# Attention stage of a two-layer kernel: how six PSUM banks are shared between maxima and scores

## The chip, the core and the metric

The kernel runs on one core of a Trainium2 chip. The metric is the device time of one execution in microseconds (us). The engines are called PE (TensorE), DVE (VectorE), ACT (ScalarE), POOL (GpSimd) and SP (SyncE, which only issues transfers here). PEld is PE's weight load, which can overlap a matmul. PSUM is the memory that PE writes: eight banks of 128 partitions by 512 float32.

## The reference

Four blocks in a row on a sequence of 2048 rows of 128: an attention, a mixture of experts, a chunked attention with a second mixture. The change lies in the last layer, in an attention with four heads of 32 columns over all 2048 rows, without a mask:

```
for head h in 0..3:
    s = q[h] @ k[h].T / sqrt(32)          # 2048 x 2048
    p = exp(s - rowmax(s))
    out[h] = (p @ v[h]) / rowsum(p)
```

The kernel takes the row maxima first, in a pass of their own, and then computes the scores again in transposed form (keys on the partitions), with the negated maximum as two more rows of the contraction, so that the exponential needs no bias.

## The kernel before, in words

The four-head stage works on 16 tiles of 128 queries (`shared_tile`, one version on each engine, `over_tiles`). Within a tile, PE walks over 16 slots; slot t stands for 128 keys. In slot t, PE issues in this order:

- the score matmul of slot t (`scores_t`, L1858): 128 keys by 4 heads x 128 queries, 512 columns, one bank. Below it is called S.
- the maximum matmul (`maximum`, L1848): 128 queries by 512 keys of one head. Below it is called M. There are 16 per tile. They run ahead: from slot 9 of tile i on they belong to tile i + 2, before that to tile i + 1. In tile 0 the first seven slots have two each. Tiles 14 (from slot 9 on) and 15 have none.
- four transposes of queries at slot 6, of the maxima at slot 11, of the output of the tile before at slot 14.
- in some slots a preparation (`PREP`): eight small matmuls or four transposes for the blocks before and after. Tiles 1 to 4, 6, 8, 10, 12 and 14 have one at slot 2; tiles 5, 7, 9, 11 and 13 have one at slot 9.
- at the end of slots 3, 8 and 14 two rounds of weighing (`weigh`, L1870 and L1877): up to three tiles of probabilities times values in three column groups, and a matmul with ones on a sum of these probabilities in the fourth, into bank 6. The rounds at slot 3 are rounds 4 and 5 of the tile before. Two rounds in a row are called the burst.

DVE reduces each bank of maxima to one column (`maximum`, L1005), cuts the finished maximum into two float32r parts at slot 8 (`cut_maximum`, L1012 to L1016), and adds the last pair of probability tiles of the tile before at slot 1 (`last_sum`, L1022). Round 5 needs that sum. It also has the query tile (L1044) and a division (L1038) at slot 3. ACT computes the exponentials (`probabilities`, L1395) and copies turned queries and maxima back (`queries` L1375, `maxima` L1379, the query tile L1409 and L1410 ahead of a tile's exponentials, `sums` L1402). POOL adds the probability tiles of each round (`whole_sum`, L693 for the first two, L698 for the third).

Every engine takes its own instructions in written order; between engines there are only semaphores. The banks before: maxima alternate between banks 0 and 1; scores go round banks 2 to 5, and one exponential reads two neighbouring banks at once (1024 columns) and raises `p_whole`. So the wait of M number n is for reduction n - 2:

```
if not (first and u < 2):
    pe.wait_ge(mx_read, i * MU + u - 1)
```

and PE's wait for a score bank stands at even slots only, for the pair two pairs before. Bank 6 collects the output, bank 7 serves transposes and preparations.

Of the kernel before, what the change touches and what calls it, by code (L numbers as in the profile page):

```python
# [6 lines left out]
P = 128  # L7
# [34 lines left out]
HM = 4  # L42
# [12 lines left out]
ROUND_SLOT = (8, 8, 14, 14, 19, 19)  # L55
MU = HM * T // 512
PREP = {(1, 2): ("s1", 0), (2, 2): ("s1", 1), (3, 2): ("s1", 2), (4, 2): ("s1", 3),
# [116 lines left out]
def bass_recurrent_two_layers(nc, A, out):  # L174
# [4 lines left out]
    with ExitStack() as ctx:  # L179
# [220 lines left out]
        def bank(n):  # L400
            return ps[:, n, :]
# [123 lines left out]
        def _(pool):  # L525
# [159 lines left out]
            def whole_sum(i, p, first):  # L685

                tiles = PIECES[p]
                o = sp[:, p % SUM_RING, :]
                held = lambda t: pm[:, t // 2 % HELD, t % 2 * HM * P:(t % 2 + 1) * HM * P]
                if not (first and p < SUM_RING):  # L690
                    pool.wait_ge(round_done, i * NR + p - SUM_RING + 1)
                pool.wait_ge(p_whole, i * PAIRS + tiles[1] // 2 + 1)
                ins = pool.tensor_tensor(o, held(tiles[0]), held(tiles[1]), ALU.add)  # L693
                if len(tiles) == 3:
                    ins.then_inc(sum_step, 1)
                    pool.wait_ge(sum_step, i * (POOL_PIECES - 1) + p)
                    pool.wait_ge(p_whole, i * PAIRS + tiles[2] // 2 + 1)
                    ins = pool.tensor_tensor(o, o, held(tiles[2]), ALU.add)  # L698
                ins.then_inc(sum_ready, 1)
# [29 lines left out]
        def _(dve):  # L729
# [271 lines left out]
            def maximum(i, u):  # L1001

                dve.wait_ge(mx_filled, i * MU + u + 1)
                b = 4 + u % 2 if isinstance(i, int) and i == 0 else u % 2
                dve.tensor_reduce(mxp[:, u // HM, u % HM:u % HM + 1], bank(b), AX.X, ALU.max).then_inc(mx_read, 1)  # L1005
# [12 lines left out]
            def last_sum(i):  # L1018

                dve.wait_ge(round_done, i * NR + NR - SUM_RING)  # L1020
                dve.wait_ge(p_whole, i * PAIRS + PAIRS)
                dve.tensor_tensor(sp[:, (NR - 1) % SUM_RING, :], pm[:, (PAIRS - 1) % HELD, 0:HM * P],  # L1022
                                  pm[:, (PAIRS - 1) % HELD, HM * P:2 * HM * P], ALU.add).then_inc(last_sum_ready, 1)
# [168 lines left out]
        def _(act):  # L1192
# [187 lines left out]

            def probabilities(i, k, first):
                act.wait_ge(st_filled, i * PAIRS + k + 1)
                if k >= HELD:
                    last = 2 * (k - HELD) + 1
                    act.wait_ge(round_done, i * NR + round_of(last) + 1)
                    act.wait_ge(sum_ready, i * POOL_PIECES + piece_of(last) + 1)
                elif not first:
                    last = 2 * (k + PAIRS - HELD) + 1
                    act.wait_ge(round_done, (i - 1) * NR + round_of(last) + 1)
                    if piece_of(last) < POOL_PIECES:  # L1390
                        act.wait_ge(sum_ready, (i - 1) * POOL_PIECES + piece_of(last) + 1)
                    else:
                        act.wait_ge(last_sum_ready, i)
                b = 2 + 2 * (k % 2)
                act.activation(pm[:, k % HELD, :], ps[:, b:b + 2, :].rearrange("p b c -> p (b c)"), ACT.Exp, scale=SCM).then_inc(p_whole, 1)  # L1395

# [55 lines left out]
            def shared_tile(i, parity, first=False, more=True):  # L1452
                if still(i, 2):
                    query_tile(i + 2, parity)
                for k in range(PAIRS):
                    if k == SUM_PAIR and not first:
                        sums(i - 1)
                    if k == QUERY_SLOT // 2 and still(i, 2):
                        queries(i + 2, parity)
                    probabilities(i, k, first)  # L1460
                    if k == TURN_SLOT // 2 and more:
# [45 lines left out]
        def _(pe):  # L1507
# [333 lines left out]
            def maximum(i, u, parity, first=False):  # L1841

                h, c = u // HM, u % HM * 512
                if u == 0 and not first:
                    pe.wait_ge(qm_ready, i + 1)
                if not (first and u < 2):
                    pe.wait_ge(mx_read, i * MU + u - 1)
                pe.matmul(bank(4 + u % 2 if first else u % 2), qm[0:R_ROWS, parity, h * P:(h + 1) * P], kr[0:R_ROWS, c:c + 512],  # L1848
                          start=True, stop=True).then_inc(mx_filled, 1)

            def scores_t(i, t, parity, first):

                if t == 0:
                    pe.wait_ge(mr_ready, i + 1)
                k = t // 2
                if t % 2 == 0 and not (first and k < 2):
                    pe.wait_ge(p_whole, i * PAIRS + k - 1)
                ins = pe.matmul(bank(2 + t % 4), kr[0:M_ROWS, t * P:(t + 1) * P], qr[0:M_ROWS, parity, :],  # L1858
                                start=True, stop=True)
                if t % 2 == 1:  # L1860
                    ins.then_inc(st_filled, 1)

            def weigh(i, r, first):
# [3 lines left out]
                for t in ROUNDS[r]:  # L1867
                    g = t % PARTS
                    pe.wait_ge(p_whole, i * PAIRS + t // 2 + 1)
                    pe.matmul(bank(6)[DM * g:DM * (g + 1), :], qkv[:, t, D + DM:D + 2 * DM],  # L1870
# [184 lines left out]
```

## Time and profile before

| | us |
|---|---|
| Median of 3 runs | 728.48 |
| Lowest and highest | 727.16, 730.0 |
| The profiled execution | 724.88 |
| Its span in the profile, first to last instruction | 722.4 |
| PE, DVE, ACT, POOL busy | 636.4, 499.6, 348.0, 322.6 |
| Mean granted clock of PE | 0.956 |

Busy times are sums over the span. A group of matmuls that overlap counts once. Start times in the timeline are from the start of the span; a number in square brackets behind a row is the idle time of the engine before it, with what ended it.

### The profile page before, as it was taken

What the parts mean: (1) busy time and instruction counts of PE and PEld (TensorE: products, weight loads), DVE (VectorE), ACT (ScalarE), POOL (GpSimd) and SP (SyncE); (2) the same over time, 40 slices, a digit from 0 to 9 for tenths busy, and PEclk for the clock granted to TensorE, in tenths of its full rate; (3) what the DMA queues carried; (4) which work ended last, traced back from release to release, by engine and by line L of the source; (5) the groups of instructions that cost most, each with busy time, mean ns of one, the idle gap of its engine ahead of it and who ended that gap; (6) DMA issues with size and microseconds to landing.
All of it is one profiled execution on the core that took longest, in us unless ns stands there. A gap on an engine that the chain in (4) does not pass through costs nothing.

```text
span 722.4 us, 12385 instructions
## 1 busy us (share of the span) xinstructions
PE 636.4 (88%) x4496; PEld 406.9 (56%) x4497; DVE 499.6 (69%) x1134; ACT 348.0 (48%) x585; POOL 322.6 (45%) x343
## 2 busy tenths in 40 slices
PE   3887899899758998877999999999999998798996
PEld 1465699767634555543555445454545443587885
DVE  7465445449475877677677787878787873678776
ACT  0542555437653555522566655666565655332222
POOL 6344300175064324402566676777676768122000
PEclk9997999999979999995999999999999999999999
DMA  9600112120000000000000000000000000000000
GB/s 305 266 1 30 44 45 76 45 55 1 0 1 2 2 1 3 2 1 1 0 1 1 1 0 1 1 1 0 1 1 1 1 1 1 1 1 15 1 15 29
DMA packets 16598, 17.30 MB, mean 24 GB/s; under 512 B 1696, under 2 KB 15008, under 8 KB 16160
## 3 DMA queue, kind: packets, MB, share of 16 engines
q1 hardware_dynamic: 15520, 14.48, 6.1%
q0 software_dynamic: 1024, 2.10, 1.0%
q8 instruction: 34, 0.56, 0.3%
q14 instruction: 20, 0.16, 0.1%
HBM read 11.34 MB, written 5.24 MB: 23 GB/s over the span
## 4 chain that ended last, share of the span: by engine, by line
PE 64%; DVE 22%; ACT 5%; issue 4%; POOL 3%; DMA 2%; SPq 0%; DVEq 0%; POOLq 0%; ACTq 0%
PE ps L1870 10%; PE ps L1848 8%; DVE region L1005 7%; PE ps L1858 5%; PE ps L1609 4%; PE ps L1592 4%; PE ps L1999 4%; PE ps L1656 3%; PE ps L1765 2%; PE ps L1988 2%; PE ps L1781 2%; PE ps L1990 2%; PE ps L1989 2%; PE ps L1646 2%; PE ps L1601 1%
## 5 line engine op out<-in xcount | busy, mean ns | idle before, releaser
L1005 DVE TENSOR_REDUCE region<-ps 128x1 f32<-128x512 f32 x256 | 168.0, 687 | 57.1 <-PE ps L1848 56.3
L1395 ACT ACTIVATE region<-ps 128x1024 f32<-128x1024 f32 x128 | 129.7, 1022 | 93.6 <-PE ps L1858 89.6
L693 POOL TENSOR_TENSOR region<-region 128x512 f32<-128x512 f32 x80 | 104.6, 1310 | 64.3 <-ACT region L1395 56.4
L1848 PE MATMUL ps<-kr,qmr 96*128 96x512 f32 x256 | 114.8, 457 | 12.5 <-DVE region L1005 8.8
L1858 PE MATMUL ps<-qmr,kr 98*128 98x512 f32 x256 | 111.2, 441 | 3.4 <-ACT region L1395 2.6
L698 POOL TENSOR_TENSOR region<-region 128x512 f32<-128x512 f32 x64 | 82.2, 1285 | 28.6 <-ACT region L1395 24.8
L1877 PE MATMUL ps<-region,ones 128*32 128x512 f32 x192 | 92.5, 603 | 2.6 <-DVE region L1022 2.6
L1870 PE MATMUL ps<-region 128*32 128x512 f32 x512 | 92.0, 599 | 0.1
L1848 PEld LDWEIGHTS ps<-kr,qmr 96*128 96x128 f32 x256 | 50.1, 197 | 55.7 <-DVE region L1005 51.4
L1858 PEld LDWEIGHTS ps<-qmr,kr 98*128 98x128 f32 x256 | 49.1, 194 | 51.1 <-issue 40.6
L1492 ACT ACTIVATE region<-ps 128x512 f32<-128x512 f32 x36 | 21.5, 598 | 62.6 <-PE ps L1990 62.6
L1609 PE MATMUL ps<-region 128*128 128x128 f32 x272 | 39.2, 293 | 9.7 <-ACT region L1249 9.7
L623 POOL DMA_INDIRECT region<-slots_out,slot x16 | 15.2, 950 | 64.9 <-DMA slots_out<-og 60.3
L1999 PE MATMUL ps<-e,region 128*128 128x128 f32 x288 | 39.8, 283 | 4.6 <-DVE region L1143 4.5
L1154 DVE SCALAR_TENSOR_TENSOR xn<-ps,region,xn 128x128 f32<-128x128 f32 x144 | 40.3, 343 | 3.4 <-PE ps L1999 3.3
L1999 PEld LDWEIGHTS ps<-e,region 128*128 128x128 f32 x288 | 37.1, 194 | 9.7 <-DVE region L1143 8.0
L1609 PEld LDWEIGHTS ps<-region 128*128 128x128 f32 x272 | 34.7, 200 | 13.8 <-ACT region L1249 13.7
L1870 PEld LDWEIGHTS ps<-region 128*32 128x32 f32 x512 | 18.6, 109 | 41.9 <-issue 39.3
L1249 ACT ACTIVATE region<-ps 128x512 f32<-128x512 f32 (+3 forms) x40 | 20.0, 531 | 43.8 <-PE ps L1601 43.5
L1592 PE MATMUL ps<-region 128*128 128x512 f32 (+3 forms) x80 | 36.5, 594 | 3.2 <-ACT region L1237 2.5
L1143 DVE TENSOR_TENSOR region<-region,ps 128x512 f32<-128x512 f32 x36 | 24.6, 685 | 20.6 <-ACT region L1492 20.3
L838 DVE TENSOR_REDUCE rmax<-ps 128x1 f32<-128x512 f32 (+3 forms) x36 | 22.5, 624 | 11.9 <-PE ps L1592 11.4
(280 smaller groups left out, 1187.6 us busy)
## 6 DMA issues: line engine op xcount, KB each, us to landing
region<-in_w SPq DMA_DIRECT2D x2, 2048.0 KB, 12.8
slots_in<-zeros SPq DMA_DIRECT2D x1, 1536.0 KB, 8.8
region<-slots_in SPq DMA_DIRECT2D x6, 256.0 KB, 2.9
slots_out<-og SPq DMA_DIRECT2D x6, 256.0 KB, 2.4
e<-in_e SPq DMA_DIRECT2D x1, 1152.0 KB, 15.5
x<-in_x SPq DMA_DIRECT2D x4, 256.0 KB, 3.4
out<-y SPq DMA_DIRECT2D x4, 256.0 KB, 2.3
e<-in_e SPq DMA_DIRECT2D x1, 576.0 KB, 16.5
```

Source lines behind the costliest of these rows:

```text
L693: ins = pool.tensor_tensor(o, held(tiles[0]), held(tiles[1]), ALU.add)
L698: ins = pool.tensor_tensor(o, o, held(tiles[2]), ALU.add)
L1005: dve.tensor_reduce(mxp[:, u // HM, u % HM:u % HM + 1], bank(b), AX.X, ALU.max).then_inc(mx_read, 1)
L1154: dve.scalar_tensor_tensor(out=a_, in0=bank(4 + n_ % 2)[:, t * P:(t + 1) * P], scalar=c_, in1=a_, op0=ALU.mult, op1=ALU.add).then_inc(e_re ...
L1395: act.activation(pm[:, k % HELD, :], ps[:, b:b + 2, :].rearrange("p b c -> p (b c)"), ACT.Exp, scale=SCM).then_inc(p_whole, 1)
L1592: pe.matmul(scores_of(i)[:, c:c + m], qT[:, P * i:P * (i + 1)], kT[:, c:c + m], start=True, stop=True).then_inc(score_done, 1)
L1609: ins = pe.matmul(o[:, 0:D], probT[:, k % 2, P * (j - b):P * (j - b + 1)], v[:, j, :], start=(j == 0), stop=(j == i))
L1848: pe.matmul(bank(4 + u % 2 if first else u % 2), qm[0:R_ROWS, parity, h * P:(h + 1) * P], kr[0:R_ROWS, c:c + 512], start=True, stop=True). ...
L1858: ins = pe.matmul(bank(2 + t % 4), kr[0:M_ROWS, t * P:(t + 1) * P], qr[0:M_ROWS, parity, :], start=True, stop=True)
L1870: pe.matmul(bank(6)[DM * g:DM * (g + 1), :], qkv[:, t, D + DM:D + 2 * DM], pm[:, t // 2 % HELD, t % 2 * HM * P:(t % 2 + 1) * HM * P], star ...
L1877: pe.matmul(bank(6)[DM * PARTS:P, :], ones[:, 0:DM], sp[:, r % SUM_RING, :], start=(r == 0), stop=(r == NR - 1), skip_group_check=True).th ...
L1999: ins = pe.matmul(bank(4 + n_ % 2)[:, t * P:(t + 1) * P], h1T[:, n_ % 2, t * P:(t + 1) * P], e2[:, e, :], start=True, stop=True)
```

## The change

The maxima go round three banks, 0, 1 and 5, and M number n waits for reduction n - 3. The scores go round three banks, 2, 3 and 4; each S waits for the exponential three before it. Each exponential reads one bank (512 columns), so there are 16 in a tile instead of 8, and `st_filled` and `p_whole` count tiles and not pairs. All waits on `p_whole` are rewritten for that. The early maxima of tile 0, computed before the stage, stay on banks 4 and 5.

```
+MAX_BANKS = (0, 1, 5)
+SCORE_BANKS = (2, 3, 4)
...
-                b = 4 + u % 2 if isinstance(i, int) and i == 0 else u % 2
+                b = 4 + u % 2 if i == 0 else MAX_BANKS[(i * MU + u) % 3]
                 dve.tensor_reduce(mxp[:, u // HM, u % HM:u % HM + 1], bank(b), AX.X, ALU.max).then_inc(mx_read, 1)
...
-                pool.wait_ge(p_whole, i * PAIRS + tiles[1] // 2 + 1)
+                pool.wait_ge(p_whole, i * NT + tiles[1] + 1)
...
-                    pool.wait_ge(p_whole, i * PAIRS + tiles[2] // 2 + 1)
+                    pool.wait_ge(p_whole, i * NT + tiles[2] + 1)
...
-                dve.wait_ge(p_whole, i * PAIRS + PAIRS)
+                dve.wait_ge(p_whole, i * NT + NT)
...
-            def probabilities(i, k, first):
-                act.wait_ge(st_filled, i * PAIRS + k + 1)
-                if k >= HELD:
-                    last = 2 * (k - HELD) + 1
-                    act.wait_ge(round_done, i * NR + round_of(last) + 1)
-                    act.wait_ge(sum_ready, i * POOL_PIECES + piece_of(last) + 1)
-                elif not first:
-                    last = 2 * (k + PAIRS - HELD) + 1
+            def probabilities(i, t, first):
+                n = i * NT + t
+                act.wait_ge(st_filled, n + 1)
+                if t % 2 == 0 and not first:
+                    last = t + 1
                     act.wait_ge(round_done, (i - 1) * NR + round_of(last) + 1)
...
-                b = 2 + 2 * (k % 2)
-                act.activation(pm[:, k % HELD, :], ps[:, b:b + 2, :].rearrange("p b c -> p (b c)"), ACT.Exp, scale=SCM).then_inc(p_whole, 1)
+                act.activation(pm[:, t // 2, t % 2 * HM * P:(t % 2 + 1) * HM * P], bank(SCORE_BANKS[n % 3]), ACT.Exp,
+                               scale=SCM).then_inc(p_whole, 1)
...
-                    probabilities(i, k, first)
+                    probabilities(i, 2 * k, first)
+                    probabilities(i, 2 * k + 1, first)
...
-                if not (first and u < 2):
-                    pe.wait_ge(mx_read, i * MU + u - 1)
-                pe.matmul(bank(4 + u % 2 if first else u % 2), qm[0:R_ROWS, parity, h * P:(h + 1) * P], kr[0:R_ROWS, c:c + 512],
+                if first and u >= 2:
+                    pe.wait_ge(mx_read, u - 1)
+                elif not first and i * MU + u >= MU + 3:
+                    pe.wait_ge(mx_read, i * MU + u - 2)
+                pe.matmul(bank(4 + u % 2 if first else MAX_BANKS[(i * MU + u) % 3]), qm[0:R_ROWS, parity, h * P:(h + 1) * P], kr[0:R_ROWS, c:c + 512],
                           start=True, stop=True).then_inc(mx_filled, 1)
...
-                k = t // 2
-                if t % 2 == 0 and not (first and k < 2):
-                    pe.wait_ge(p_whole, i * PAIRS + k - 1)
-                ins = pe.matmul(bank(2 + t % 4), kr[0:M_ROWS, t * P:(t + 1) * P], qr[0:M_ROWS, parity, :],
-                                start=True, stop=True)
-                if t % 2 == 1:
-                    ins.then_inc(st_filled, 1)
+                n = i * NT + t
+                if n >= 3:
+                    pe.wait_ge(p_whole, n - 2)
+                pe.matmul(bank(SCORE_BANKS[n % 3]), kr[0:M_ROWS, t * P:(t + 1) * P], qr[0:M_ROWS, parity, :],
+                          start=True, stop=True).then_inc(st_filled, 1)
...
-                    pe.wait_ge(p_whole, i * PAIRS + t // 2 + 1)
+                    pe.wait_ge(p_whole, i * NT + t + 1)
```

## Rows read from the trace of the kernel before

**Rows 1.** The page, busy time of each engine over the span.
```profile
PE 636.4 (88%) x4496; PEld 406.9 (56%) x4497; DVE 499.6 (69%) x1134; ACT 348.0 (48%) x585; POOL 322.6 (45%) x343
```

**Rows 2.** Waits, 331 to 614 us: who waited for whom; total, times, longest.
```profile
ACT region L1395 <- PE ps L1858: 89.6, 61, 2.8
...
DVE region L1005 <- PE ps L1848: 53.8, 72, 3.2
PEld ps L1848 <- DVE region L1005: 41.6, 90, 0.9
```

**Rows 3.** Windows: length, busy time (instructions) of PE to POOL, granted clock, DMA.
```profile
331.00:348.00 17.00, 16.55 (x48) 8.62 (x49) 11.57 (x20) 5.39 (x9) 6.31 (x5) 0.58 0.00 1
...
384.00:402.00 18.00, 17.70 (x100) 9.38 (x100) 13.71 (x26) 11.18 (x16) 12.36 (x10) 1.00 0.00 1
```

**Rows 4.** Timeline of PE, tile 5: start, duration, instruction, count.
```profile
422.85 0.50 PE L1858 MATMUL ps<-qmr,kr 98*128 98x512 f32 x1
423.19 0.40 PE L1848 MATMUL ps<-kr,qmr 96*128 96x512 f32 x1
...
423.89 0.40 PE L1858 MATMUL ps<-qmr,kr 98*128 98x512 f32 x1
424.37 0.50 PE L1848 MATMUL ps<-kr,qmr 96*128 96x512 f32 x1
...
426.08 0.63 PE L1870 MATMUL ps<-region 128*32 128x512 f32 x3
...
426.96 0.59 PE L1870 MATMUL ps<-region 128*32 128x512 f32 x1
...
427.94 0.50 PE L1858 MATMUL ps<-qmr,kr 98*128 98x512 f32 x1
```

**Rows 5.** Timeline of DVE, tile 5.
```profile
423.62 1.97 DVE L1005 TENSOR_REDUCE region<-ps 128x1 f32<-128x512 f32 x3 [1.74 <-PE ps L1848]
425.51 0.68 DVE L1022 TENSOR_TENSOR region<-region 128x512 f32<-128x512 f32 x1
```

**Rows 6.** Timeline of PE, tile 4: score of slot 15, first round burst.
```profile
405.46 0.50 PE L1858 MATMUL ps<-qmr,kr 98*128 98x512 f32 x1
...
409.37 0.63 PE L1870 MATMUL ps<-region 128*32 128x512 f32 x3
```

**Rows 7.** Timeline of PE, tile 4, slot 6.
```profile
412.27 0.40 PE L1858 MATMUL ps<-qmr,kr 98*128 98x512 f32 x1
412.74 0.50 PE L1848 MATMUL ps<-kr,qmr 96*128 96x512 f32 x1
```

**Rows 8.** Timeline of DVE, first tile, one slot's two reductions.
```profile
334.21 1.29 DVE L1005 TENSOR_REDUCE region<-ps 128x1 f32<-128x512 f32 x2 [0.29 <-PE ps L1848]
```

**Rows 9.** Timeline of ACT, tile 5.
```profile
423.39 1.02 ACT L1395 ACTIVATE region<-ps 128x1024 f32<-128x1024 f32 x1 [2.75 <-PE ps L1858]
424.31 0.30 ACT L1409 ACTIVATE region<-region 128x128 fp32r<-128x128 f32 x1
...
424.71 2.04 ACT L1395 ACTIVATE region<-ps 128x1024 f32<-128x1024 f32 x2
...
430.54 0.60 ACT L1375 ACTIVATE qmr<-ps 96x512 fp32r<-96x512 f32 x1 [0.58 <-PE ps L1829]
431.04 1.01 ACT L1395 ACTIVATE region<-ps 128x1024 f32<-128x1024 f32 x1
```

**Rows 10.** Timeline of all engines, tile 14.
```profile
581.41 1.95 ACT L1395 ACTIVATE region<-ps 128x1024 f32<-128x1024 f32 x2 [2.74 <-PE ps L1858]
...
583.50 1.27 POOL L693 TENSOR_TENSOR region<-region 128x512 f32<-128x512 f32 x1 [2.06 <-ACT region L1395]
583.53 1.79 DVE L1022 TENSOR_TENSOR region<-region 128x512 f32<-128x512 f32 x1
```

**Rows 11.** Timeline of DVE and then of POOL, tile 8.
```profile
487.11 0.17 DVE L1016 TENSOR_TENSOR region<-region 128x4 fp32r<-128x4 f32 x1
...
487.13 1.30 POOL L698 TENSOR_TENSOR region<-region 128x512 f32<-128x512 f32 x1
```

## The prediction, made before the change was run

> **What bounds the kernel now.** I read the page's busy shares first: TensorE (PE) leads with 88%, VectorE (DVE) has 69% [rows 1]. The change touches only the four-head attention, which by the first and last exponential runs from 331 to 614 us, so everything else was read in that stretch. The chain of waits there has three large entries: ACT waits for score matmuls 89.6 us, DVE waits for maximum matmuls 53.8 us, and PE's weight loads wait for DVE's reductions 41.6 us in 90 waits [rows 2]. The last two point at each other: DVE idles and PE idles, over the same two banks. The windows say that PE is busy 17.7 of 18 us at full granted clock in a steady stretch, with DVE at 13.7, ACT at 11.2 and POOL at 12.4; only the first tile runs near half clock (0.58) [rows 3]. "Busy" overstates PE, since a matmul that waited a little is hidden by the overlap of its neighbours; so I read start times instead.
>
> Call S the score matmul and M the maximum matmul of a slot. In tile 5 PE issues S, M, S, M at 0.23 to 0.24 us each (423.19 to 423.89 is three issues), until M of slot 1 waits: 0.48 instead of 0.24 after its predecessor [rows 4]. DVE needs 1.97 us for three reductions, starts 0.64 apart [rows 5], so a slot costs DVE 0.64 and PE 0.47. With two banks, M may start only when the reduction two before it has ended. During the round burst (two rounds of weighing, 1.86 us from 426.08 to 427.94 [rows 4]) DVE has at most two full banks, 1.3 us of work, and then idles: 1.74 us before its next reduction [rows 5]. So neither is saturated: PE waits for DVE between bursts and DVE for PE across them.
>
> **The change, part by part.**
>
> *Third bank for the maxima.* M now waits for the reduction three before it. I walk tile 5 from S of slot 15 (time 0). M15 at 0.34, then an issue each 0.235, so M0 0.81, M1 1.28, M2 1.75, M3 2.22, burst at 2.55. DVE starts its reductions at 0.77, 1.41, 2.05 as now; the ring asks M2 to wait until the first ends (1.46), M3 until the second ends (2.10): both are met. The burst is now at 3.23 (426.08 less 422.85 [rows 4]): 0.68 less. This holds for the five tiles with nothing prepared at slot 2 (5, 7, 9, 11, 13). The eight tiles 1 to 4, 6, 8, 10 and 12, and tile 14, have eight small matmuls there; their stretch is now 3.91 [rows 6], and only the first stall (0.24, and about 0.1 in the restart of the next issue) is lost in it: 0.36 less. Slots 4 to 8 have one stall of 0.24 at slot 6 (412.27 to 412.74 is 0.47 [rows 7]), in 11 tiles; in tiles 6, 10 and 14 the transposes behind it wait for DVE's residual anyway, nothing there: 2.6. Slots 9 to 14 have two such stalls: 0.47 in tiles 0 to 4, 8 and 12 (3.3), 0.4 in the five odd ones with a preparation (1.9), 0.1 in 6 and 10, where the variances on DVE are the wait (0.3): 5.5. Stretch A: 5 x 0.68 + 9 x 0.36 = 6.6. Together 14.7 us. Check from the waits: 90 less 14 in the first tile, times 0.24, is 18 us, an upper bound.
>
> *First tile.* It computes two maxima a slot, near half clock. A slot takes 1.29 for two reductions and 0.29 idle, 1.58 [rows 8]. With three banks it is DVE's 1.28 or three issues of 0.43: 1.29. Seven slots: 2.0 less. PE is then denser, and the clock, which by the mean of 0.58 was at its half level (1.2 GHz) for some 14 of the 17 us [rows 3], could rise sooner: slots 7 and 8 and a transpose would go from 0.43 to 0.24 an issue, up to 1.5 more. Bounds 0 and 1.5; I take 0.
>
> *Scores by single bank.* The ring shrinks from four banks in pairs to three singles, but an exponential may start after one score. PE's own wait for ACT is small already. After the burst the first score's exponential still starts 0.54 after it. With `sums` ahead of exponential 4 and the queries' copy ahead of 6, I find no score that waits: three banks are 1.4 us at PE's pace, and each copy stands beside a burst or a transpose. Nothing.
>
> *Exponentials one bank at a time.* One of 1024 columns is followed by the next instruction after 0.92 (423.39 to 424.31 [rows 9]); one of 512 columns from PSUM after 0.50 (430.54 to 431.04 [rows 9]). So 16 x 0.5 = 8.0 a tile instead of 7.4. Bounds: 0.47 and its full duration 0.60, 7.5 to 9.6 a tile. ACT is idle a third of the stretch [rows 3], so all of this is covered by PE; without that cover it would be 0.6 a tile. The extra increments and waits are sequencer work on queues that show no gap at the present per-matmul waits: nothing, at most 0.02 x 16 x 16 = 5 us if each wait on a score showed.
>
> *What is late next.* The exponentials of a pair no longer arrive together, so POOL's first sum of a tile (tiles 0 and 1) starts earlier and may meet DVE's `last_sum`, both being sums of two SBUF operands. In tile 14 this already happens: POOL starts at 583.50, DVE's sum at 583.53 and it takes 1.79 us instead of 0.68 [rows 10, 5]. Elsewhere DVE starts 2.66 after S15 (425.51 [rows 5]) and POOL only after the pair: 424.71 + 1.0 + 0.14 less 422.85 is 3.0 [rows 9]. Now: exponential 15 at 0.54, then 0.50, two copies of 0.20 each, 0.48, and the last's 0.59: done at 2.51; POOL follows 0.14 later (581.41 + 1.95 to 583.50 [rows 10]): 2.65. DVE is at 2.66. How close may it be? At 487 us DVE's small sum starts 0.02 ahead of POOL's and is not held [rows 11]; in tile 14 it is 0.03 behind and is. Here DVE is 0.01 behind, with an error of 0.03. If POOL wins, `last_sum` ends at 2.65 + 1.82 = 4.47, and the ones matmul of round 5, due at 2.55 + 0.88 = 3.43 (426.08 to 426.96 [rows 4]), waits until 4.50: 1.07 in each of the five bare tiles; in the eight prepared ones it is due at 3.55 + 0.88 = 4.43, so 0.07. That takes 5 x 1.07 + 8 x 0.07 = 5.9 back.
>
> The rule for this in the Trainium skill ("SBUF — State Buffer", section "SBUF: two separate sides") is an exclusive lock: whichever of the two starts first holds the shared port pair for its whole instruction. By that rule alone the order of starts decides, POOL wins and the sum is the lower one; by the row of tile 14 the same.
>
> *Tail.* In tiles 14 and 15 there are no maxima to wait for; ACT, then POOL's eight sums back to back set the pace. Single exponentials release the first of them about 0.5 earlier: 0.5. Bounds 0 and 1.
>
> **The sum.** 14.7 + 2.0 + 0.5 = 17.2 less without the clash, 11.3 with it. The profiled execution is 724.88 us (span 722.4); the median of the runs shown is 728.48, 0.5% above it. I take the differences off the median: 711.3 without, 717.2 with, in round figures 717.
>
> **The rivals.**
> 1. *POOL wins the port in the bare tiles (forecast), 717, chance 0.42.* For it: the two starts above. Own range 714 to 720.
> 2. *DVE wins it, 711, chance 0.33,* 709.5 with an early clock. For it: 0.01 us is inside the error, and the start stamps need not be the moment of the claim. Against: tile 14.
> 3. *More of DVE's small sums are held, 720 to 725, chance 0.12.* DVE is busy 13.7 of 18 us, so 13.2 of a tile's 17.4 (405.46 to 422.85 [rows 6, 4]); each further held sum adds 1.1. PE's unstalled tile is, by the same walk, 2.55 + 3.1 + 4.1 + 3 x 1.86 = 15.3. With `last_sum` held DVE is at 14.3, with one more it is the bound at 15.4, and every one after that costs its 1.1 in full: half of rival 1's gain, or all but 4 us of it.
> 4. *The other side: slower, 732 to 747, chance 0.05.* One mechanism, the same port: if four more of DVE's SBUF operations are held in each tile, DVE needs 13.2 + 4.4 = 17.6 against the present 17.4, 3 us over 15 tiles, and with five more 18.7, 19 us. It decides from the fourth on. Against: now only one or two of a tile are held, and the reductions, which read PSUM, start 0.64 apart whatever POOL does.
> 5. *The clock falls.* In the stage it is 1.00 throughout although PE waits in every slot [rows 3]; the first tile shows the price, 0.43 instead of 0.24 an issue. A deeper ring makes PE denser, which speaks against it: 0.01. The Trainium skill ("TensorE: Matmul & The Clock Gate", section "A second HAM failure mode: psum-queue depth-cycling") tells of a kernel that cycled through banks, idled briefly between groups and oscillated between the clocks. By it the two-bank ring should show dips; this trace shows none.
> 6. *No change, chance 0.07:* the stalls only move, because another wait (ACT's copies into `xnT`, POOL's sums at round 3) ends just behind each. POOL's 12.4 of 18 us [rows 3] are 12.0 a tile, of 15.3, so it would have to be late by place, not by sum.
>
> **How the numbers follow.** Forecast 717. The range takes in rivals 1 and 2 with the early clock and most of 3: 709 to 722. Faster by over 0.5% (3.6 us, about what a measurement of this kernel can tell from no change): 1, 2 and nearly all of 3, 0.87; within it 0.07; slower (4 and 5) 0.06.
>
> **What the profile after would show.** The 41.6 us of weight loads waiting for DVE mostly gone; a tile's stretch before its first burst at 2.55 without the clash, 3.6 with it (bare) and 3.55 (prepared); slots 4 to 8 at 3.1, 9 to 14 at 4.1 in plain tiles. `last_sum` at 1.8 us in most tiles would show the clash, at 0.68 its absence; then 711 is right. Exponentials of 512 columns about 0.5 apart; first tile's slots at 1.29. I would be wrong if PE's weight loads waited for ACT in place of DVE, if exponentials were over 0.6 apart, or if DVE had no idle time left.

## The result and the profile after

The changed kernel takes 703.78 us (median of 10 executions, 696.13 to 705.81), the kernel before 728.35 beside it (10 executions, 723.22 to 733.63). The ratio is 0.9649, interval 0.9612 to 0.9687: 24.6 us faster. The forecast was 717.0, 11.3 us faster, and the time lies below the range of 709 to 722. The direction was right and the gain was more than twice the forecast. A ratio and its interval compare only executions in the faster of two states that these kernels show, while a median is over all of them, so a ratio can differ a little from the quotient of the two medians beside it.

The page after, busy time of each engine and the two groups that the change made different, to be held against [rows 1]; and one window of steady tiles, with the columns of [rows 3]:

```profile
PE 622.3 (89%) x4496; PEld 413.6 (59%) x4497; DVE 489.4 (70%) x1134; ACT 352.9 (50%) x713; POOL 326.6 (47%) x343
...
L1007 DVE TENSOR_REDUCE region<-ps 128x1 f32<-128x512 f32 x256 | 161.5, 683 | 45.0 <-PE ps L1850 44.5
L1393 ACT ACTIVATE region<-ps 128x512 f32<-128x512 f32 x256 | 137.1, 600 | 60.0 <-PE ps L1860 60.0
```

```profile
375.00:393.00 18.00, 18.00 (x109) 10.91 (x107) 14.33 (x28) 12.46 (x27) 13.44 (x11) 1.00 0.01 1
```

ACT has 128 more instructions and only 5 us more busy time. In 18 us PE now runs 109 matmuls, at the same granted clock of 1.00 (2.4 GHz). Before, it ran 106 in the same window and 100 in that of [rows 3]: the windows don't cut the same slots, so the count says little about the gain. The lines have moved by two: S is L1860, M is L1850, a reduction L1007, `last_sum` L1024, an exponential L1393.

The waits of the profile after, 330 to 600 us (total, times, longest), against [rows 2]:

```profile
ACT region L1393 <- PE ps L1860: 60.0, 50, 2.5
...
DVE region L1007 <- PE ps L1850: 40.3, 34, 3.2
...
PEld ps L1860 <- ACT region L1393: 20.7, 32, 1.4
...
PEld ps L1850 <- DVE region L1007: 9.7, 19, 2.5
```

The weight loads' wait for DVE fell from 41.6 us in 90 waits to 9.7 in 19. A new one stands beside it: the score's weight load waits for an exponential, 20.7 us. PE's timeline shows what both mean. This is tile 5, slot 15 to the burst, against [rows 4]:

```profile
416.72 0.51 PE L1860 MATMUL ps<-qmr,kr 98*128 98x512 f32 x1
417.06 0.40 PE L1850 MATMUL ps<-kr,qmr 96*128 96x512 f32 x1
...
417.77 0.39 PE L1860 MATMUL ps<-qmr,kr 98*128 98x512 f32 x1
418.00 0.40 PE L1850 MATMUL ps<-kr,qmr 96*128 96x512 f32 x1
...
418.47 0.39 PE L1850 MATMUL ps<-kr,qmr 96*128 96x512 f32 x1
418.80 0.50 PE L1860 MATMUL ps<-qmr,kr 98*128 98x512 f32 x1
419.13 0.40 PE L1850 MATMUL ps<-kr,qmr 96*128 96x512 f32 x1
419.46 0.63 PE L1870 MATMUL ps<-region 128*32 128x512 f32 x3
```

M of slot 1 starts at 418.00, 0.23 after S; before, it came 0.48 after. No maximum waits here. Only S of slot 3, due at 418.70, starts at 418.80, and the next M comes 0.33 after it in place of 0.235. So the burst begins at 2.74, not at the walked 2.55. DVE, ACT and POOL in the same tile:

```profile
417.50 1.89 DVE L1007 TENSOR_REDUCE region<-ps 128x1 f32<-128x512 f32 x3 [1.48 <-PE ps L1850]
419.30 0.68 DVE L1024 TENSOR_TENSOR region<-region 128x512 f32<-128x512 f32 x1
```

```profile
417.26 0.60 ACT L1393 ACTIVATE region<-ps 128x512 f32<-128x512 f32 x1 [2.07 <-PE ps L1860]
417.75 0.30 ACT L1408 ACTIVATE region<-region 128x128 fp32r<-128x128 f32 x1
417.95 0.30 ACT L1409 ACTIVATE region<-region 128x128 fp32r<-128x128 f32 x1
418.15 2.05 ACT L1393 ACTIVATE region<-ps 128x512 f32<-128x512 f32 x4
```

```profile
419.37 2.99 POOL L695 TENSOR_TENSOR region<-region 128x512 f32<-128x512 f32 x2 [1.89 <-ACT region L1393]
```

Three reductions take from 417.50 to 419.30, so they start 0.60 apart; in [rows 5] they took from 423.62 to 425.51, 0.63 apart. POOL's first sum starts 419.37 - 416.72 = 2.65 after S of slot 15, exactly as forecast, but DVE's `last_sum` was already there, at 2.58, and takes 0.68. So it is in tiles 1 to 13. In tile 14 POOL is 0.32 ahead and the sum is held, as it was in [rows 10]; that burst is 1.85 long all the same:

```profile
564.70 1.28 POOL L695 TENSOR_TENSOR region<-region 128x512 f32<-128x512 f32 x1 [1.92 <-ACT region L1393]
565.02 1.51 DVE L1024 TENSOR_TENSOR region<-region 128x512 f32<-128x512 f32 x1
```

**Where the 24 us are.** I cut the stage at the bursts: from the first S to the start of the burst of tile 15, slot 14. That takes 279.85 us before and 255.73 after, 24.1 less, which is the difference of the medians but for half a microsecond. The two profiled spans differ by only 20.2 (722.4 and 702.2), because in the first profile of the kernel before the stage began at 331.40 and after the change at 335.63. The code ahead of it is the same; over all 13 profiles the stage began between 330.6 and 339.5, so this start says nothing of the change. The gaps between bursts, by stretch (A is slots 15 to 3, B 4 to 8, C 9 to 14; a bare tile has no preparation at slot 2, a prepared one has):

| stretch | before | after | forecast | sum gained | sum forecast |
|---|---|---|---|---|---|
| A, bare, 5 tiles | 3.23 | 2.74 | 2.55 | 2.5 | 3.4 |
| A, prepared, 9 tiles | 3.91 | 3.43 | 3.55 | 4.3 | 3.2 |
| B, 11 tiles | 3.32 (bare tiles 3.43) | 2.98 (3.09) | 3.1 | 3.8 | 2.6 |
| B, tiles 6, 10, 14 | 3.74, 3.74, 3.73 | 3.68, 3.69, 3.14 | no change | 0.7 | 0 |
| C, 7 tiles | 4.58 (tile 0 4.14) | 3.89 (3.44) | 4.1 | 4.9 | 3.3 |
| C, five odd tiles | 4.93 to 5.02 | 4.35 to 4.73 | 0.4 less | 2.6 | 1.9 |
| C, tiles 6 and 10 | 5.43 | 4.75 | 0.15 less | 1.35 | 0.3 |
| first tile, to its first burst | 14.04 | 10.42 | 2.0 less | 3.6 | 2.0 |
| tail, tiles 14 and 15 | | | | 0.4 | 0.5 |
| bursts | 1.85 each | 1.85 | clash | 0 | -5.9 |

The gained sums make 24.1 (before rounding); the forecast ones 17.2, less 5.9.

### The profile page after: what moved, and what is told of

Same layout as the page of the kernel before. It is cut to its first block, busy times and chain, and to the rows that moved or that the text cites. A ratio compares the mean times of both kernels' runs of the same rounds, so it can differ in the third digit from the quotient of the medians.

```text
span 702.2 us, 12512 instructions
## 1 busy us (share of the span) xinstructions
PE 622.3 (89%) x4496; PEld 413.6 (59%) x4497; DVE 489.4 (70%) x1134; ACT 352.9 (50%) x713; POOL 326.6 (47%) x343
## 3 DMA queue, kind: packets, MB, share of 16 engines
q0 software_dynamic: 1024, 2.10, 1.0%
## 4 chain that ended last, share of the span: by engine, by line
PE 72%; DVE 16%; ACT 5%; issue 3%; DMA 2%; POOL 1%; SPq 0%; DVEq 0%; POOLq 0%
PE ps L1870 12%; PE ps L1860 9%; PE ps L1850 8%; PE ps L1609 5%; PE ps L1592 4%; PE ps L1999 4%; PE ps L1656 3%; DVE region L1007 2%; PE ps L1765 2%; PE ps L1781 2%; PE ps L1988 2%; PE ps L1990 2%; PE ps L1989 2%; DMA region<-slots_in 2%; PE ps L1601 1%
## 5 line engine op out<-in xcount | busy, mean ns | idle before, releaser
L1007 DVE TENSOR_REDUCE region<-ps 128x1 f32<-128x512 f32 x256 | 161.5, 683 | 45.0 <-PE ps L1850 44.5
L1393 ACT ACTIVATE region<-ps 128x512 f32<-128x512 f32 x256 | 137.1, 600 | 60.0 <-PE ps L1860 60.0
L695 POOL TENSOR_TENSOR region<-region 128x512 f32<-128x512 f32 x80 | 109.1, 1366 | 52.9 <-ACT region L1393 49.4
L1860 PE MATMUL ps<-qmr,kr 98*128 98x512 f32 x256 | 112.0, 442 | 2.6 <-ACT region L1393 1.8
L1850 PE MATMUL ps<-kr,qmr 96*128 96x512 f32 x256 | 107.1, 428 | 7.3 <-DVE region L1007 6.8
L700 POOL TENSOR_TENSOR region<-region 128x512 f32<-128x512 f32 x64 | 82.1, 1283 | 11.8 <-ACT region L1393 7.9
L1860 PEld LDWEIGHTS ps<-qmr,kr 98*128 98x128 f32 x256 | 49.0, 192 | 53.9 <-issue 27.2
L1850 PEld LDWEIGHTS ps<-kr,qmr 96*128 96x128 f32 x256 | 50.8, 200 | 23.1 <-DVE region L1007 16.0
L1492 ACT ACTIVATE region<-ps 128x512 f32<-128x512 f32 x36 | 21.5, 597 | 62.5 <-PE ps L1990 62.5
L651 POOL TENSOR_SCALAR region<-region,mask 128x512 f32<-128x512 f32 x12 | 18.6, 1571 | 26.8 <-ACT region L1329 26.8
```

The costliest lines, as they stand in the source:

```text
L1393: act.activation(pm[:, t // 2, t % 2 * HM * P:(t % 2 + 1) * HM * P], bank(SCORE_BANKS[n % 3]), ACT.Exp, scale=SCM).then_inc(p_whole, 1)
L1850: pe.matmul(bank(4 + u % 2 if first else MAX_BANKS[(i * MU + u) % 3]), qm[0:R_ROWS, parity, h * P:(h + 1) * P], kr[0:R_ROWS, c:c + 512], s ...
L1860: pe.matmul(bank(SCORE_BANKS[n % 3]), kr[0:M_ROWS, t * P:(t + 1) * P], qr[0:M_ROWS, parity, :], start=True, stop=True).then_inc(st_filled, 1)
```

## The experiments

Each kernel ran beside the kernel before on the same chip. "Stage" is the stretch defined above, read from each kernel's profile.

**The changed kernel again, as a measure for the others.**

> The changed kernel once more, as the yardstick for the others of this call and to see what two executions of the same code differ by. Its first profile had the four-head stage (first score matmul to the first matmul of the last burst but one, tile 15 slot 14) at 255.7 us, where the kernel before had 279.8, and the median 24.6 us less. Expected of both theories: ratio to the kernel before 0.961 to 0.969, stage 255.7 within 0.5 us; the work ahead of the stage may differ by up to 4 us, since in the two profiles so far the stage started at 331.4 (before) and 335.6 (after) with the same code ahead of it.

Measured: 703.30 against 729.74, ratio 0.9691 [0.9618, 0.9763]; stage 255.71. Gap by gap the stage repeats within 0.03 us, so stages can be compared more finely than the medians, which scatter by some us.

**Two outstanding maxima on three banks.** Everything of the change stays but the freedom that the third bank gives.

```
-                elif not first and i * MU + u >= MU + 3:
-                    pe.wait_ge(mx_read, i * MU + u - 2)
+                elif not first and i * MU + u >= MU + 2:
+                    pe.wait_ge(mx_read, i * MU + u - 1)
```

> The changed kernel, but a maximum matmul waits for the reduction two before it and no longer three, on the same three banks. Theory (the third outstanding maximum is the whole gain): the stage returns to 278 to 281 us, ratio 0.995 to 1.005, weight loads waiting for DVE back at about 90, reductions 0.64 apart again, first tile 14.0 us to its first burst. Rival (scores and exponentials bank by bank bring a part of it, as ACT and POOL get work sooner): stage 268 to 274, ratio 0.98 to 0.99.

Measured: 727.48 against 729.74, ratio 1.0016 [0.9969, 1.0062]; stage 279.63. The gain is gone within the interval, so without the third outstanding maximum the rest of the change brings nothing in sum. The waits, same columns, 330 to 620 us:

```profile
PEld ps L1850 <- DVE region L1007: 44.7, 94, 2.5
```

And here the clash that I forecast appears. DVE and POOL, two tiles:

```profile
428.36 1.97 DVE L1007 TENSOR_REDUCE region<-ps 128x1 f32<-128x512 f32 x3 [1.74 <-PE ps L1850]
430.25 1.81 DVE L1024 TENSOR_TENSOR region<-region 128x512 f32<-128x512 f32 x1
...
447.47 0.68 DVE L1024 TENSOR_TENSOR region<-region 128x512 f32<-128x512 f32 x1
```

```profile
430.23 1.28 POOL L695 TENSOR_TENSOR region<-region 128x512 f32<-128x512 f32 x1 [2.57 <-ACT region L1393]
...
447.46 1.83 POOL L695 TENSOR_TENSOR region<-region 128x512 f32<-128x512 f32 x1 [2.66 <-ACT region L1393]
```

At 430 POOL's stamp is 0.02 ahead and DVE's sum takes 1.81; at 447 it is 0.01 ahead and yet POOL is the one held, with 1.83. The reductions are 0.63 apart again (428.36 to 430.25), so the sum comes at 2.67 after S of slot 15 (427.58), where the forecast had put it. POOL wins the port in 10 of tiles 1 to 13, DVE in tiles 6, 8 and 11. In tiles 5, 7, 9 and 13 the burst is 2.26 to 2.28 long in place of 1.86: the price is 0.4 a tile, not the 1.07 forecast, because with the old stalls the burst starts later (3.23) and the ones matmul is due later.

Stretch by stretch, this kernel is not the kernel before. The clash costs it 1.7 us in the bursts, and it gains 1.2 in C of the five odd tiles (tile 5: 4.93 before, 4.68 here, 4.35 with the change), 0.4 in the first tile and 0.4 in the tail. None of that needs the third outstanding maximum. In the odd tiles the transposes of the maxima at slot 11 need bank 7, which ACT first has to copy out. Here are the copy and the transposes in tile 5, in the kernel before and then in this one:

```profile
434.67 0.59 ACT L1433 ACTIVATE xnT<-ps 128x512 f32<-128x512 f32 x1
435.41 0.62 PE L1838 MATMUL ps<-ident,region 128*98 128x128 f32 x4
```

```profile
439.48 0.60 ACT L1432 ACTIVATE xnT<-ps 128x512 f32<-128x512 f32 x1
440.22 0.61 PE L1838 MATMUL ps<-ident,region 128*98 128x128 f32 x4
```

Before, the transposes start 0.48 after the maximum matmul ahead of them (434.93), because the copy stands behind an exponential of 1024 columns; behind one of 512 columns it comes in time, and they start 0.23 after theirs (439.99).

**Two maxima banks, four single score banks.** The third bank goes to the scores.

```
-MAX_BANKS = (0, 1, 5)
-SCORE_BANKS = (2, 3, 4)
+MAX_BANKS = (0, 1)
+SCORE_BANKS = (2, 3, 4, 5)
...
-                if n >= 3:
-                    pe.wait_ge(p_whole, n - 2)
+                if n >= 4:
+                    pe.wait_ge(p_whole, n - 3)
```

> The changed kernel with the banks dealt the other way: two for the maxima (0, 1), four single ones for the scores (2 to 5), exponentials still one bank at a time. It is the second half of the change without the first, with one score bank more. Theory (third outstanding maximum is the gain, the single exponentials bring nothing by themselves): stage 279 to 281 us as the kernel before and as the run with two outstanding, ratio 0.995 to 1.005; last_sum held by POOL in part of the bare tiles. Rival (a fourth score bank gives the slack): stage under 277.

Measured: 727.89 against 729.17, ratio 0.9975 [0.9943, 1.0006]; stage 280.44, and the weight loads' wait for DVE is 42.7 us in 93 waits. Giving the scores the bank brings nothing. Here too C of the five odd tiles gains 1.2 without a third outstanding maximum and the clash costs 0.4 in tiles 5 and 7. With the run above it says that single exponentials and their waits cost nothing in sum; the step "nothing" of the prediction holds for the total, not for its parts.

**Four maxima banks, two score banks.** One bank more in the same direction.

```
-MAX_BANKS = (0, 1, 5)
-SCORE_BANKS = (2, 3, 4)
+MAX_BANKS = (0, 1, 5, 4)
+SCORE_BANKS = (2, 3)
...
-                    pe.wait_ge(mx_read, i * MU + u - 2)
+                    pe.wait_ge(mx_read, i * MU + u - 3)
...
-                    pe.wait_ge(p_whole, n - 2)
+                    pe.wait_ge(p_whole, n - 1)
```

> The changed kernel with four banks for the maxima and two for the scores. If a third maximum outstanding is enough, as I now hold, the fourth brings nothing, and the scores are late: score n waits for exponential n-2, which ends 1.13 after its score starts, so two slots cost 1.18 and not 0.94: about 0.12 a slot, more at the copies: stage 275 to 290, weight loads of scores waiting for ACT well over 100 times. Rival (DVE still idles 1.48 us across a burst, so a fourth bank helps): stage under 256.

Measured: 737.57 against 729.17, ratio 1.0128 [1.0085, 1.017]; stage 293.09, above the 275 to 290 expected. Three dips of the granted clock (from 560, 608 and 625 us on) lie in this profile, and the bursts that they fall on are 3.2 us longer together, so the stage without them would be at the upper edge of what was expected. Waits, 330 to 620 us:

```profile
PEld ps L1860 <- ACT region L1393: 58.6, 102, 1.1
...
PEld ps L1850 <- DVE region L1007: 2.1, 5, 0.7
```

The fourth maxima bank takes the last of the waits for DVE away (2.1 us), and two score banks put 58.6 us of waits for ACT in their place. Of the three splits of six banks that were run, three and three is the fastest.

**ACT's copies behind the first exponentials.** The new stall in bare tiles was S of slot 3, and ahead of exponential 0 stand two copies of 0.20 each. They move behind exponentials 0 and 1:

```
             def shared_tile(i, parity, first=False, more=True):
-                if still(i, 2):
-                    query_tile(i + 2, parity)
                 for k in range(PAIRS):
...
                     probabilities(i, 2 * k + 1, first)
+                    if k == 0 and still(i, 2):
+                        query_tile(i + 2, parity)
```

> The changed kernel with ACT's two copies into the query tile issued behind the exponentials of tiles 0 and 1 and not ahead of them. POOL's first sum then starts 0.4 us earlier, at 2.25 after the score of slot 15, ahead of DVE's last sum at 2.58. Theory (the clash of the prediction is real and was missed by 0.07 us only): last_sum takes about 1.5 us or more in most tiles, the stretch before the first burst of a tile goes into or behind it, round 5 waits: bare tiles about 0.6 to 0.9 longer per tile between the bursts A and B, prepared ones hardly, so 3 to 5 us more than the changed kernel. Rival (nothing waits for that sum): no clash cost, and the 0.2 us that the score of slot 3 now waits for ACT in the five bare tiles goes away, 1 us less.

Measured: 706.09 against 729.74, ratio 0.974 [0.9674, 0.9807]; stage 257.93, 2.2 longer than the changed kernel's, less than the 3 to 5 expected: the bursts take 3.5 more, but the gaps of A and B in the bare tiles give back 1.5. The gap of stretch A in the bare tiles is 2.55, which confirms that the copies made S of slot 3 wait. But the exponentials, and with them POOL, now come earlier, and POOL takes the port. DVE, POOL and PE in tile 5 (S of slot 15 at 414.78):

```profile
417.36 1.50 DVE L1024 TENSOR_TENSOR region<-region 128x512 f32<-128x512 f32 x1
```

```profile
417.04 1.28 POOL L695 TENSOR_TENSOR region<-region 128x512 f32<-128x512 f32 x1 [1.49 <-ACT region L1393]
```

```profile
417.33 0.63 PE L1870 MATMUL ps<-region 128*32 128x512 f32 x3
...
418.22 1.02 PE L1870 MATMUL ps<-region 128*32 128x512 f32 x2
418.92 1.04 PE L1877 MATMUL ps<-region,ones 128*32 128x512 f32 x2
419.89 0.50 PE L1860 MATMUL ps<-qmr,kr 98*128 98x512 f32 x1
```

POOL is 0.32 ahead. DVE's sum lasts until 418.86, and the ones matmul of round 5 waits: 418.92 is when it starts, 1.59 into the burst and not 0.88. The burst is 2.56 to 2.58 long in place of 1.85, in all five bare tiles. This is rival 1 of the prediction at work, at 0.71 a tile.

**The same, with `last_sum` one slot earlier on DVE**, so that it is in front of POOL whatever ACT does.

```
-                    if t == 1 and not first:
+                    if t == 0 and not first:
                         last_sum(i - 1)
```

> As the run with the later copies, and DVE's last_sum moved from slot 1 to slot 0, so that it starts near 1.98 after the score of slot 15 and wins against POOL at 2.25. Theory: last_sum at 0.68 us, the stretch before the first burst of bare tiles at 2.55 instead of 2.74, stage 1 us shorter than the changed kernel, 2 us if tiles with a preparation gain too. Rival (three banks of maxima are drained too late with the sum ahead of the reduction): maximum matmuls of slots 3 to 5 wait, stage 1 to 3 us longer.

Measured: 700.12 against 729.74, ratio 0.9667 [0.9587, 0.9748]; stage 254.06, 1.65 less than the changed kernel. Of that, 0.27 lie in the first tile, where the clock rose earlier, as it also did in one run of the changed kernel (below); the bare tiles give the rest, the prepared ones nothing. DVE in tile 5:

```profile
415.25 1.29 DVE L1007 TENSOR_REDUCE region<-ps 128x1 f32<-128x512 f32 x2 [1.48 <-PE ps L1850]
416.45 0.68 DVE L1024 TENSOR_TENSOR region<-region 128x512 f32<-128x512 f32 x1
417.05 1.88 DVE L1007 TENSOR_REDUCE region<-ps 128x1 f32<-128x512 f32 x3
```

The sum takes 0.68, the gap is 2.55 and the burst 1.85: the walked tile, at last. Repeated beside a third run of the changed kernel:

> The changed kernel as the yardstick for the next run on the same chip: stage 255.7 within 0.3 us.

> The copies behind the first two exponentials and last_sum at slot 0 again, to see by runs beside the changed kernel what the profile says is 1.65 us of stage: stage 254.1 within 0.3 us, median 1 to 4 us below the changed kernel. No difference in the medians would mean that the part ahead of the stage hides it in its own spread.

The changed kernel: 703.73 against 728.36, ratio 0.9647 [0.9608, 0.9686], stage 257.64. The other: 701.29, ratio 0.9638 [0.9608, 0.9669], stage 254.01. Its medians lie 3.2 and 2.4 us below the changed kernel's in the two comparisons, and the stage of 254.0 repeats. The intervals of the ratios overlap, so the timings alone don't prove it faster; the stage is shorter by 1.65, or 1.4 without the first tile. The changed kernel's stage missed the 255.7 expected by 1.9: 2.2 more in the tail, where the granted clock fell, less 0.3 in the first tile:

```profile
585.00:590.00 5.00, 4.72 (x23) 1.29 (x20) 0.00 (x0) 3.33 (x7) 4.84 (x4) 0.66 0.00 0
```

In the first profile after the change that window is at 1.00. Dips near the stage's end also appear in one execution of the next kernel and in the profiles with two and with four maxima banks, four of the 13 in all. What brings them about is open.

**Two outstanding maxima in the first tile alone**, to price that term by itself.

```
-                    pe.wait_ge(mx_read, i * MU + u - 2)
+                    pe.wait_ge(mx_read, i * MU + u - (1 if i == 1 else 2))
```

> The changed kernel, but the maxima of tile 1, most of which are issued during tile 0, wait for the reduction two before (two outstanding); all others as changed. Theory: the first tile, from its first score to its first burst, goes from 10.4 back to 13.6 to 14.0 us and everything else stays: stage 259.0 to 259.5. If the early rise of PE's clock is a result of the third bank in that tile, the clock stays at half for some 12 us after the first score again, where the runs of the changed kernel had 4 to 7. Rival (the clock rises by chance of the phase, whatever is issued): it rises within 7 us here too, and the first tile takes 12 us or less.

Measured: 708.57 against 729.17, ratio 0.9722 [0.9694, 0.975]; stage 261.69, more than the 259.0 to 259.5 expected. The first tile is 13.75 in place of 10.42. The remaining 2.6 lie in the first burst (2.31 in place of 1.86) and in the tail, where the clock dipped again. The same kernel and the kernel before, one execution more of each:

> The kernel with two outstanding maxima in the first tile only, a second time. In its first profile the first tile took the expected 13.75 us, but the stage was 261.7 and not 259.0 to 259.5, with the granted clock at 0.66 to 0.84 in the last 15 us of the stage. If that dip was of that execution alone, the stage is now 259.0 to 259.5 and the last two tiles take what they take in the changed kernel; if it belongs to the kernel, the dip is there again. Either way the clock stays at half for 12 us or more after the first score.

> The kernel before once more with a profile. Its first profile had the stage start at 331.4 us and a profiled time of 724.88, 3.5 below its median. If that was the luck of the part ahead of the stage, this one starts between 333 and 337 us, with the stage itself again at 279.9 within 0.5 us from first score to the burst of tile 15, slot 14.

The first: 703.49, stage 260.78, first tile 13.76, no dip in the tail, and still above the 259.0 to 259.5 expected. Its excess over 255.73 is 5.05, of which 3.34 lie in the first tile and 1.7 in the first burst, which took 3.55 since the clock was still at half:

```profile
342.62:345.62 3.00, 3.00 (x13) 1.31 (x16) 1.76 (x4) 2.05 (x4) 1.61 (x2) 0.50 0.00 0
```

The kernel before again: 729.78, stage 279.97 starting at 336.81, first tile 14.04: the same stage as in the first profile (279.85), begun 5.4 us later. But tile 14, on which the forecast of the clash rested ([rows 10]), came out the other way. POOL's stamp is again the earlier one, and DVE has the port:

```profile
589.02 1.83 POOL L693 TENSOR_TENSOR region<-region 128x512 f32<-128x512 f32 x1 [2.10 <-ACT region L1395]
589.03 0.68 DVE L1022 TENSOR_TENSOR region<-region 128x512 f32<-128x512 f32 x1
```

The four profiles of kernels with two outstanding maxima throughout hold 28 such pairs of `last_sum` and POOL's first sum, with POOL's stamp 0.013 to 0.026 us ahead. To the thousandth of a microsecond they sort themselves: where POOL is ahead by 0.017 or more it has the port (19 pairs), by 0.015 or less DVE has it (5), and at 0.016 it is two each. So the stamps seem to be off against each other by about 0.016, which is an inference from these pairs alone.

**The first tile's clock.** Windows from the first S on, the kernel before and then the changed one; the third figure from the right is the granted clock:

```profile
331.40:334.40 3.00, 3.00 (x6) 1.85 (x7) 1.48 (x3) 1.17 (x3) 0.00 (x0) 0.50 0.00 0
...
340.40:343.40 3.00, 3.00 (x9) 1.79 (x9) 2.42 (x5) 0.60 (x1) 1.28 (x1) 0.50 0.02 5
343.40:346.40 3.00, 3.00 (x18) 1.56 (x20) 1.79 (x4) 1.51 (x2) 0.97 (x1) 0.67 0.00 0
```

```profile
335.63:338.63 3.00, 3.00 (x7) 2.38 (x8) 1.77 (x3) 1.45 (x4) 0.24 (x1) 0.50 0.00 0
338.63:341.63 3.00, 3.00 (x8) 2.12 (x8) 3.00 (x6) 1.27 (x3) 1.72 (x2) 0.50 0.00 0
341.63:344.63 3.00, 2.67 (x9) 1.45 (x9) 3.00 (x6) 1.12 (x2) 1.88 (x2) 0.90 0.00 0
```

Before, the clock is at its lower level (1.2 GHz) for 14 us after the first S; after, for 6.6. In all profiles with two outstanding maxima in the first tile (before twice, the one with two outstanding, two and four banks, this one twice) it was 13.5 to 17.3 us, in all with three or four (the changed kernel three times, the versions with moved copies, four and two banks) 3.8 to 6.7 us. The changed kernel and this one differ in this one wait alone, so the earlier rise is a result of the third outstanding maximum; by what way it comes about, no run shows. DVE and PE of the first tile after the change:

```profile
336.86 5.13 DVE L1007 TENSOR_REDUCE region<-ps 128x1 f32<-128x512 f32 x8 [3.22 <-PE ps L1850]
```

```profile
340.04 1.05 PE L1850 MATMUL ps<-kr,qmr 96*128 96x512 f32 x2
...
341.32 1.03 PE L1850 MATMUL ps<-kr,qmr 96*128 96x512 f32 x2
```

Eight reductions run without a gap, and a slot takes 341.32 - 340.04 = 1.28, the 1.29 forecast against [rows 8]'s 1.58.

## Why the prediction was wrong, by its own steps

- **The bound: right.** PE and DVE waited for each other over two banks. With the third bank the 41.6 us of [rows 2] are 9.7, and with two outstanding on three banks they are 44.7 and the gain is gone. From there to the changed kernel the stage loses 23.9 us.
- **The clash of POOL's sum with `last_sum`: the step that failed,** 5.9 of the 13.4 us between forecast and result. The mechanism exists and POOL's half of the walk was exact (2.65). The failed number is DVE's 2.66. I carried the reductions' spacing of 0.64 from [rows 5] into a kernel in which nothing makes them wait: that spacing was a property of the two-bank ring, and with the banks ready they are 0.60 apart. So DVE is at 2.58, 0.07 ahead instead of 0.01 behind, and `last_sum` takes 0.68. The second failure is the reading of the tie: I took one pair, tile 14 in [rows 10], as the rule that a stamp 0.01 behind loses. In the second profile of the same kernel the same pair went to DVE, and so did all pairs with POOL ahead by 0.015 or less, so even the walked 0.01 spoke for DVE and not for POOL. The run with two outstanding has the old spacing, a lead for POOL of 0.013 to 0.019, and the clash in 10 tiles of 13; the run with the copies moved brings POOL 0.32 ahead and has it too, at 0.71 a tile. Rival 2, the case without the clash (711, chance 0.33), is what came true in all tiles but 14, and even its time was 7 us too high, for the terms below. By the rule of the Trainium skill ("SBUF — State Buffer", section "SBUF: two separate sides"), an exclusive lock held for a whole instruction, it is the order of starts that decides; the traces agree, with DVE's sum at 1.50 us where POOL is 0.32 ahead and at 0.68 where DVE is 0.07 ahead, but not for the pairs up to 0.016 apart, such as that at 447.46 and 447.47, where the later stamp won.
- **The price of a stall in B and C: too small.** I took 0.24 for each and counted the restart of the next issue (0.1) in A alone. It follows every stall: in [rows 7] M waits 0.47 after S, and the next issue stood at 413.08, 0.34 later; after the change it is 0.22 behind. A stall costs 0.34. In B that is 1.1 more in 11 tiles; in C, with two stalls a stretch, 1.6 more in the plain tiles (7 x 2 x 0.1 explains 1.4). In the five odd tiles C gained 2.6 and not 1.9, but for another reason: only 1.4 of it needs the third outstanding maximum. The other 1.2 is there with two outstanding as well: it is the wait for ACT's copy out of bank 7, which the single exponentials bring forward and which I had counted among the stalls of the ring.
- **Tiles 6, 10 and 14: wrong in part.** I had said that other waits cover the stalls there. In B of tiles 6 and 10 that holds (0.06 and 0.05). In C of the same tiles it does not, 0.68 each in place of 0.15, nor in B of tile 14, 0.59 in place of nothing. There the waits stood one behind the other. I measured these gaps and didn't follow each of their waits.
- **Stretch A: the sum near, its parts not.** 6.8 us against 6.6. Bare tiles gained 0.49 and not 0.68. "I find no score that waits" was wrong: S of slot 3 waits for exponential 0, which the two copies hold back by 0.4. With the copies moved the gap is 2.55. Prepared tiles gained 0.48 and not 0.36, since before the change M of slot 1 had a second, small wait with a restart of its own.
- **First tile: 3.6 and not 2.0.** The slots went to 1.28 as forecast. The clock rose earlier, inside the bound of 1.5 that I had named and set at 0; with it the case is 3.5. But 0.4 of the 1.6 is there with two outstanding maxima on three banks too (13.65), under a late clock. The rest fits the earlier clock, but isn't proportional to it: in the third run of the changed kernel the clock rose after 3.8 us and not 6.6, and the first tile was only 0.3 shorter (10.13).
- **Single scores, single exponentials: right in sum, not in parts.** Exponentials are 0.48 to 0.50 apart ([rows 9] gave 0.50), and the two runs with two outstanding maxima are level with the kernel before. But the "nothing" is made of the clash (1.7 lost in the bursts with three banks) and of gains in C of the odd tiles, the first tile and the tail (2.0). In the changed kernel the clash is absent from the bare tiles and the gains stay.
- **Tail: right,** 0.4 against 0.5, and 0.4 with two outstanding maxima as well, so it comes from the single exponentials as forecast.
- **The clock in the stage: right.** It is 1.00 in the steady tiles before and after. The oscillation that the Trainium skill tells of ("TensorE: Matmul & The Clock Gate", section "A second HAM failure mode: psum-queue depth-cycling") shows in neither.

By terms: 17.2 forecast without the clash against 24.1 is 6.9, made of 1.8 in B, 3.3 in C, 1.6 in the first tile, 0.2 in A and -0.1 in the tail, with rounding. With the clash's 5.9, and 0.6 by which the medians (728.48 and 703.78) differ more than the stages, that is the miss of 13.4.

## What to carry to other kernels

A ring of buffers between two engines can cost both of them although neither is saturated; look at start times, not at busy shares, and price each stall with the restart of the issue behind it. Durations and spacings read while a ring holds an engine back belong to that ring: before using one in the walk of a kernel without the wait, find a stretch in which the same operation had its input ready. Change one thing at a time to price a term: here two outstanding maxima on three banks showed gains and losses of the single banks that cancel. Where two engines take the same port within 0.1 us of each other, don't forecast who wins but write the order so that it can't matter, as the earlier `last_sum` does; only with it did the moved copies pay. And one pair from one execution says little about a near tie: the second profile of the kernel before had it the other way.

## What the hardware showed that I had not expected

- Three reductions of 128 x 512 from PSUM start 0.60 us apart when their banks are full and 0.63 when each waits for a matmul released by the reduction two before.
- After a matmul that waited, the next issue comes 0.33 to 0.34 us later instead of 0.235.
- The earlier stamp doesn't always have the shared port: with POOL ahead by 0.017 to 0.026 us it went to POOL in all of 19 pairs (DVE's sum 1.79 to 1.81 us), with POOL ahead by 0.013 to 0.015 to DVE in all of 5 (POOL's sum 1.83 or 1.84 us).
- In the first 3 us of the first tile PE's busy time reads 3.00 in both kernels, and still the clock rises after 3.8 to 6.7 us with three or four outstanding maxima and after 13.5 to 17.3 us with two.
- The clock fell for a while near the stage's end (a mean of 0.66 over 5 us) in four of the 13 profiles. The two kernels among these that were profiled more than once had it in one execution and not in the others.
